# Two orders of the query copies and row transfers on SyncE in a latent attention layer

### What does this kernel compute?

```python
x = x + 0.5 * L0_ffn(layernorm(x))
x = x + L0_attn(layernorm(x))          # here
x = x + 0.5 * L0_ffn(layernorm(x))
x = x + 0.5 * L1_ffn(layernorm(x))     # fp4 blocks
x = x + L1_attn(layernorm(x))
x = x + 0.5 * L1_ffn(layernorm(x))

# L0_attn
q = einsum('bld,dhk->blhk', x, Wq)
latent = einsum('bld,dc->blc', x, Wkv_down)
k = einsum('blc,chk->blhk', latent, Wk_up)
v = einsum('blc,chk->blhk', latent, Wv_up)
attn = softmax(where(causal, einsum('bqhd,bkhd->bhqk', q, k) / sqrt(64), min))
return einsum('bqhd,hdo->bqo', einsum('bhqk,bkhd->bqhd', attn, v), Wout)
```

### What was edited?

SyncE's program for the latent layer is put in another order. Before, all three copies of group 2 stood ahead of the row transfer of pair 0, and all three of group 3 ahead of that of pair 2. Now the row transfer of pair 0 comes first, then the two high copies of group 2, the rows of pair 1, the low copy of group 2, the rows of pair 2, the two high copies of group 3, the rows of pair 3, the low copy of group 3, and the rows of pairs 4 to 7. Transfers, sizes and semaphores are the same, and so are the programs of the other engines.

```diff
 def att_sync(sp, k, s):
 
-    def project(g):
+    def copies(g):
         c, heads = 2 * (g % 2), slice(G * g, G * g + G)
-        sp.wait_ge(s.qh, g + 1)
-        for r in (0, 64):
+
+        def high(r):
+            sp.wait_ge(s.qh, g + 1)
             sp.dma_start(k.stack[r:r + LD, heads, :].bitcast(F32), k.qpair[:, c, :].bitcast(F32))\
               .then_inc(s.qst[g % 2], 16)
-        sp.wait_ge(s.ql, g + 1)
-        sp.dma_start(k.stack[32:64, heads, :].bitcast(F32), k.qpair[:, c + 1, :].bitcast(F32))\
-          .then_inc(s.qst[g % 2], 16)
-
-    project(0)
-    project(1)
-    for g in range(NG):
-        if g + 2 < NG:
-            project(g + 2)
-        for pair in (2 * g, 2 * g + 1):
-            heads = slice(2 * pair, 2 * pair + 2)
-            att_sync_maxima(sp, k, s, pair, k.stack[ROWS:ROWS + 2, heads, :])
+
+        def low():
+            sp.wait_ge(s.ql, g + 1)
+            sp.dma_start(k.stack[LD:2 * LD, heads, :].bitcast(F32), k.qpair[:, c + 1, :].bitcast(F32))\
+              .then_inc(s.qst[g % 2], 16)
+        return high, low
+
+    def rows(pair):
+        heads = slice(2 * pair, 2 * pair + 2)
+        att_sync_maxima(sp, k, s, pair, k.stack[ROWS:ROWS + 2, heads, :])
+
+    for g in range(2):
+        high, low = copies(g)
+        high(0)
+        high(2 * LD)
+        low()
+    (high2, low2), (high3, low3) = copies(2), copies(3)
+    rows(0)
+    high2(0)
+    high2(2 * LD)
+    rows(1)
+    low2()
+    rows(2)
+    high3(0)
+    high3(2 * LD)
+    rows(3)
+    low3()
+    for pair in range(4, 2 * NG):
+        rows(pair)
```

### Where does the old version spend its time?

How to read it: one execution, slowest core, us unless ns; L and a number is a source line. 1 busy time by engine, 2 the same in 40 slices (tenths; PEclk the granted TensorE clock), 3 DMA queues, 4 the chain that set the end, 5 groups by cost and what they waited for, 6 DMA issues and landing times.

```text
span 270.9 us, 5102 instructions; the slowest of 8 cores (267.3 to 270.9 us)
## 1 busy us (share of the span) xinstructions
PE 227.5 (84%) x1933; PEld 172.0 (63%) x1933; DVE 183.0 (68%) x662; ACT 99.5 (37%) x193; POOL 113.2 (42%) x116
## 2 busy tenths in 40 slices
PE   5689549859599998988987699998989999997755
PEld 5579228637346555787856587665757566795654
DVE  0466964836537777263799832999897955788990
ACT  2142213115346574304612124545545564301111
POOL 2284999000540936022325412526764455023440
PEclk9669855866859999999999989999999999999997
DMA  5960078431600000003000003600000000000001
GB/s 128 244 174 9 1 117 116 75 44 38 81 1 6 1 4 1 2 2 39 4 0 0 0 2 82 150 4 4 5 1 4 4 4 2 2 0 0 2 0 39
DMA packets 8840, 9.43 MB, mean 35 GB/s; under 512 B 1872, under 2 KB 6032, under 8 KB 8784
## 3 DMA queue, kind: packets, MB, share of 16 engines
q1 hardware_dynamic: 7328, 7.80, 15.8%
q10 hardware_dynamic: 1488, 1.31, 1.9%
HBM read 3.74 MB, written 0.26 MB: 15 GB/s over the span
## 4 chain that ended last, share of the span: by engine, by line
DVE 40%; PE 29%; issue 14%; DMA 7%; POOL 5%; ACT 3%; SPq 0%; POOLq 0%; ACTq 0%; DVEq 0%
PE bank L522 5%; PE bank L448 5%; DVE bank L786 4%; DMA stack<-mrow 4%; PE bank L424 4%; DVE nmax L786 3%; DMA x<-in_x 3%; DVE arena L910 3%; PE bank L463 3%; DVE arena L1141 2%; DVE mm L801 2%; DVE arena L1143 2%; POOL rstd L229 2%; DVE nrm L236 2%; PE bank L648 2%
## 5 line engine op out<-in xcount | busy, mean ns | idle before, releaser
L786 DVE CUSTOM_DVE_ANT_0 bank<-bank,mask_q 128x512 f32<-128x512 f32 (+3 forms) x128 | 59.7, 512 | 28.7 <-issue 28.3
L699 ACT ACTIVATE probs<-bank 128x512 f32<-128x512 f32 x64 | 37.6, 596 | 42.5 <-PE bank L458 41.8
L198 PEld LDWEIGHTS bank<-ident 128*128 128x128 f32 x326 | 45.0, 207 | 5.2 <-issue 2.1
L198 PE MATMUL bank<-ident 128*128 128x128 f32 x326 | 46.3, 290 | 1.6 <-POOL ident L1373 1.6
L910 POOL TENSOR_TENSOR arena<-probs,decay 128x384 f32<-128x384 f32 (+1 forms) x20 | 28.5, 1445 | 23.2 <-ACT probs L696 15.9
L229 POOL TENSOR_TENSOR rstd<-ve,half_neg 128x2 f32<-128x2 f32 x12 | 8.4, 701 | 48.4 <-DVE ve L222 48.4
L424 PE MATMUL bank<-kst,stack 96*128 96x512 f32 (+3 forms) x64 | 25.0, 457 | 1.3 <-DVE nmax L786 0.8
L935 POOL TENSOR_TENSOR arena<-probs 128x1536 f32<-128x1536 f32 x3 | 10.3, 3447 | 36.7 <-ACT probs L696 36.7
L448 PE MATMUL bank<-stack,kst 98*128 98x384 f32 (+2 forms) x64 | 18.6, 361 | 6.4 <-DMA stack<-mrow 6.4
L458 PE MATMUL bank<-mask_k,ident_b 128*128 128x256 bf16 (+1 forms) x80 | 22.1, 276 | 0.0
L424 PE MATMUL bank<-stack,qpair 96*128 96x512 f32 (+3 forms) x64 | 20.7, 385 | 0.9 <-DVE nmax L786 0.4
(11 more groups left out here) (159 smaller groups left out, 445.8 us busy)
## 6 DMA issues: line engine op xcount, KB each, us to landing
stack<-qpair SPq DMA_DIRECT2D x12, 256.0 KB, 5.6
decay<-in_decay SPq DMA_DIRECT2D x1, 640.0 KB
kst<-split SPq DMA_DIRECT2D x3, 192.0 KB, 3.2
qpair<-split SPq DMA_DIRECT2D x3, 192.0 KB, 3.8
probs<-in_L_attn_Wq ACTq DMA_DIRECT2D x1, 512.0 KB, 5.1
w<-in_L_ffn_W SPq DMA_DIRECT2D x2, 256.0 KB, 8.7
probs<-in_L_attn_Wout ACTq DMA_DIRECT2D x2, 256.0 KB, 10.4
x<-in_x SPq DMA_DIRECT2D x2, 128.0 KB, 7.5
```

Of the source, the lines that this page charges most:

```text
L198: pe.matmul(k.bank[bank][:, 0:P], k.ident[:, :], k.ident[:, :], start=True, stop=True)
L699: act.activation(k.probs[:, g % 2, head, PCOL[j]:PCOL[j] + 512], src[:, :], ACT.Exp)\
L786: last = dve.tensor_tensor_reduce(src[:, c:c + w], src[:, c:c + w], k.mask_q[:, L - w:], -1.0, -NEG, ALU.add, ALU.min, k.nmax[:, g % 2, i, ...
```

### What were the times without the change?

| | before |
|---|---|
| time, median of 3 runs | 273.75 us (273.22 to 283.63) |
| the profiled execution's own time | 272.78 us |
| span of its slowest core (core 3) | 270.9 us |
| TensorE matmul busy | 227.5 us, 84% |
| VectorE busy | 183.0 us, 68% |
| chain that ended last: TensorE / VectorE / transfers | 29% / 40% / 7% |
| of that chain, the row transfers into the stack | 4% |
| a query copy (256 KB) from issue to landing, median | 5.6 us |
| a 64 KB copy into qpair in the later attention layer | 2.0 us |
| latent attention, about | 37 to 120 us of the span |

### What happened to the run time?

Change in run time: -4.4%.

The kernel took 261.57 us (median of four runs, 260.41 to 263.56) against 273.73 us before: a ratio of 0.956, with a 95% interval of 0.9517 to 0.9603. 12.2 us are gone. The profiled execution itself took 261.24 us, and its slowest core, core 5, spans 259.5 us.

What follows compares the result with a forecast made beforehand. The prediction took TensorE to carry the chain through the latent layer, held up by late row transfers. 3.19 us of first idle time plus 6.4 us from three pair periods made 9.6 us saved: 264.2 us, range 260.5 to 268.0.

Steps and rivals of the forecast that it cites:

- The mechanism: Latent layer: rows of pairs 0 and 2 wait behind copies, 6.16 and 5.70 us on the chain; TensorE idles, then half clock.
- What is meant by "behind": SyncE's transfers in the latent layer: pair 0's 8 KB row transfer is issued right behind three 256 KB query copies.
- The timing of the rows of pairs 1 and 3: Latent layer, behind two high copies: pair 1's rows land near 58.5 us, wanted near 60; group 3 has similar margins.
- The strongest counter-case: Latent layer: four shorter waits replace two, each with half clock; two more of about 3 us give 280; slower 0.03.
- The sum: Latent layer: 3.19 us for the first idle time plus 6.4 us from three pair periods, together 9.6 us saved.
- the undisturbed pair period: Latent layer, read from 82.67 to 94.25 us: 5.79 us each; three take 17.4 instead of 23.73, giving back 6.4.
- the first term: Latent layer, before pair 0's first score product: TensorE's idle time of 3.19 us is won back.
- nearly all of the layer's gain would reach the kernel: Whole kernel: TensorE carries the chain through the latent layer, so nearly all of the 9.6 us was let through.

### Why was the prediction right, and where its sum was off?

The main cause of the measured outcome: before, the row maxima of pairs 0 and 2 went out behind three query copies of 256 KB each, landed late, and left TensorE idle for 3.19 and 3.25 us; with each idle time its granted clock fell from 1.00 to 0.50. With the rows first, both are gone: the layer, from the maxima of pair 0 to its first addition into x, went from 67.95 to 55.80 us, 12.15 us, and the kernel from 273.7 to 261.6.

- **The mechanism.** The prediction's steps, that rows wait behind copies, that TensorE then idles, and that each wait also slows the work behind it, were right. Moving only group 2's copies behind the rows gave half: 268.2 us, one wait of 3.37 us left. Leaving two copies ahead in place of three left waits of 1.2 to 1.9 us and 270.4 us.
- **What is meant by "behind".** The prediction spoke of the place in issue order. It is a matter of time and not of the queue: with the rows issued from ScalarE's own queue while the copies were in flight, the wait was the same 3.22 us, the kernel took 274.7 us, and the first packet of the rows ran 4.1 to 5.2 us after its issue, when the copies were nearly through.
- **The timing of the rows of pairs 1 and 3.** Behind two copies, they were to land before they are wanted, and TensorE shows no wait for them after. The margin is small: with all three copies ahead of them they were 0.70 and 0.58 us late, the clock held, and the kernel took 260.9 us, the same. So sending the copies as two and then one was not needed.
- **The strongest counter-case**, four shorter waits with half clock behind each, at 280 us, did not come. The product of no pair waits for its rows after.
- **The sum.** 9.6 us were predicted, 12.15 came, and 264.2 us was therefore 2.6 too high. The term that was mis-sized is the undisturbed pair period, the time from one pair's transposes of the maxima to the next pair's. It was taken as 5.79 us from the stretch of 82.67 to 94.25 us, three of them 17.4; after, the three took 4.56, 4.38 and 6.48, together 15.42. In the later stretch TensorE also forms the weighted values (L522) and the tile sums (L463); in after's timeline the first of these products stands at 67.22 us, so the first two periods are without them, and VectorE was busy 3.9 of each 4 us there. The three together are about 2.0 us: the first two gave 2.6 more than predicted, and the third 0.7 less, mainly through a new wait that the last section describes. The remaining 0.6 is the first term: 3.19 us was the idle time alone, while the stretch around it shrank by 3.78, 0.43 of it more because the first main product ran at half clock (0.72 us from it to the next transposes, against 0.29). That nearly all of the layer's gain would reach the kernel was right, 12.15 of 12.2 us.
- **Idle time and clock.** On the slowest core the two are about equal. With TensorE kept at work through the waits, the transfers as late as before, the layer less that work took 55.0 us, so that of 12.95 us lost before 6.44 were idle and 6.5 the clock (5.7 against the 55.80 us of after). On two of the eight cores of before the clock was down for less long, 10.2 us in the layer against 17.1, and cost some 4.4 us: 65.6 us, with 6.2 and 6.3 us of idle time. And in the run with two copies ahead one core kept the clock, and its layer was 5.75 us shorter than that of another core with waits equal within 0.28 us.

### What carries over to other kernels?

Issue the small transfer that an engine is about to wait for ahead of the large ones that are wanted later; another queue does not replace this: here the rows' packets ran only when the copies were nearly through, from either queue. When a wait on TensorE is priced, the stretch behind it belongs to the price: look at its granted clock, here nearly as costly as the wait itself. And an undisturbed period has to be read from a stretch that does the same work, not from the next one that looks calm.

### What did the runs show of the hardware that was not expected?

A short idle time can cost the clock and need not. With two copies ahead of the rows of pairs 0 and 2, waits of 1.2 to 1.9 us brought half clock on seven cores and left full clock on the eighth; with all three copies ahead of the rows of pairs 1 and 3, waits of 0.58 to 0.94 us left it at 1.00 on all eight. What decides, the runs do not tell.

A new small wait came up after the change, 0.66 us of TensorE ahead of the maxima of pair 4. The timeline of all engines around it:

```profile
69.83 2.36 POOL L938 TENSOR_TENSOR arena<-arena,probs 128x1024 f32<-128x1024 f32 x1
...
70.48 1.74 DVE L799 CAST mm<-nmax 128x8 fp32r<-128x8 f32 x1
...
72.26 0.17 DVE L801 TENSOR_TENSOR mm<-nmax,mm 128x8 f32<-128x8 f32 x1
```

A cast of 8 columns, 0.17 us where no GpSimd instruction was under way when it began, took 1.74 us. It ends at 72.22, when GpSimd's addition ends at 72.19. In before no cast of this layer fell into such an addition up to pair 4. The Trainium skill, SBUF — State Buffer, Who interferes with whom, says that a cast of VectorE in its two-port form and a GpSimd instruction shut each other out for a whole instruction; this row agrees, with 1.57 us of delay, though it does not show the form. Where TensorE was kept at work through the waits, this cast met no addition and took 0.17 us, and the pair period took 5.58 us against 6.48. That difference of 0.9 us covers the 0.8 by which the layer of after is longer than the 55.0 us read from those runs.
